# ScalarE's step in a tuned decoder block: the copy of the transposed probabilities moves between the halves of K and the halves of Q

## The chip, the cores and the metric

The kernel runs on one core of one Trainium2 chip. The metric is the device time of one execution in microseconds (us); shorter is better. The five engines work at the same time, each through its own list of instructions in order, and they wait for each other through semaphores: TensorE (PE, matmuls), VectorE (DVE), ScalarE (ACT, activations and copies), GpSimd (POOL) and SyncE (SP, here only DMAs).

## The reference, cut to what matters

One pre-norm decoder layer over `x` of 4 x 256 x 256: grouped attention with block selection, then a cross-attention whose probabilities stand in for its output, then a routed feed-forward.

```python
x = x + attn(layernorm(x))      # 16 heads, 4 groups of K and V, D = 128, RoPE
#   q, k, v = projections; q, k rotated: [x1*cos - x2*sin, x2*cos + x1*sin]
#   gate = mean of k over each chunk of 32 keys, times q; the top 4 chunks of 8 stay
#   probs = softmax(masked scores * D**-0.5);  o = probs @ v;  o @ wo
x = x + xattn(ctx, ctx, masks, layernorm(x))   # softmax(scores * layernorm(x)), masked
x = x + ffn(layernorm(x))       # one of 32 masked experts for each token, by argmax of a router
```

## The kernel before, in words

The attention runs as 32 steps: 4 batches `b` of 8 steps `l`, `v = 8b + l`. A step treats two heads of a group of four, so two steps share one K. The first and the last batch are written out; batches 1 and 2 are a loop on each engine. Weights and activations are split in a high and a low part (`w_hi`, `w_lo`, `xnT_hi`, `xnT_lo`, `oT_hi`, `oT_lo`), so that three products in a reduced type make up a full one. The order on each engine is written by hand; nothing is scheduled by a program.

The steps are a pipeline over the engines. Step `l`, by its lines:

- PE: `scores(v)` (L989 to L992) into a PSUM bank; then the projections for step `l+2`, K (L967, even steps alone) and Q (L974); `transpose_probs(v-1)` (L1000, six transposes); `output(v-2)` (L1020, 12 products); `weigh(v-1)` (L1009 and L1010), which needs the transposed probabilities in SBUF. In step 0 it ends with the two V projections (L980). In step 5 it also transposes the normed rows of the next batch (L917, before L1000), and in step 7 it works on the rows of the batch before (L917, L1109).
- ACT, before the change: the halves of K and of Q (`halves`, L384 and L385: the projection's upper and lower half copied, exchanged, from PSUM to `qs`), in step 5 the copy of the next batch's normed rows (L424), the copy of the transposed probabilities `pT` (L429), the four exponentials with their sums (L434, L436), the high part of the weighed values (L378), the four normalisations (L450, L451). Step 0 adds the values (L460); steps 3 and 7 add exponentials of the batch before (`post_act`, L468 and L477).
- DVE: the choice of chunks and the row minima (`softmax_max`, L509 to L645), which release the exponentials; the cosine part of K and then Q (`times_cos`, L509), which waits for the halves since both read the same PSUM bank; the reciprocals (L650), which wait for the exponentials; `ot_lo` (L509), which waits for L378; sums over K's chunks (L583); then work of another batch: splits of weights (`split_lo`, L538, batch 0), the next batch's normed rows (L544 in step 3, L552 in step 4), and the rows of the batch before (`post_dve`).
- POOL: the sine part (L278) as soon as the halves are there, the sum with the cosine part (L281), for K and then for Q; then one expert's masked weights (L329), 512 columns.

A projection of PE waits until the bank that it overwrites has been read by ACT and by DVE. So the first V projection (L980) of step 0 waits for the cosine part of that step's K. The transposes of step `v` wait for the normalisations of step `v-1`. `USES` names what a step projects:

```python
USES = {0: ["K", "Q", "V0", "V1"], 1: ["Q"], 2: ["K", "Q"], 3: ["Q"],
        4: ["K", "Q"], 5: ["Q"], 6: ["K", "Q"], 7: ["Q"]}
```

After the last step follow the last batch's rows, the routing, and 32 experts' products on the sorted rows, all as a tail.

Of the kernel before, what the change touches and what calls it, by code (L numbers as in the profile page):

```python
# [40 lines left out]
def program(nc, x, ctxT, smask, kmask, wq, wk, wv, wo, xw, ffw, ffscale, masks, tables, consts, causal, out, scratch):  # L41
# [15 lines left out]
    with ExitStack() as ctx:  # L57
# [142 lines left out]
        def use(b, l, name):  # L200

            return PRE + N_USE * b + USE0[l] + USES[l].index(name)

        def bank(l, name):
            return (PRE + USE0[l] + USES[l].index(name)) % 2

        def rope(b, l, name):

            return PRE + N_ROPE * b + ROPE0[l] + (0 if name == "K" or l % 2 else 1)

        def need(eng, s, n):

            if not isinstance(n, int) or n > 0:
                eng.wait_ge(s, n)
# [153 lines left out]
        def _(act):  # L368
# [4 lines left out]
            def split_hi(i):  # L373
                act.wait_ge(weight_loaded[i], 16)
                nc.scalar.activation(w_hi[:, i, :], raw[SLICES[i]], ACT.Copy).then_inc(w_hi_ready, 1)

            def copy_ot(dst, s_):
                nc.scalar.activation(dst, ot[:, :], ACT.Copy).then_inc(s_, 1)  # L378

            def halves(i, r, n_, bk, width):  # L380
                act.wait_ge(proj_filled, n_ + 1)
                need(act, rotation_done, r - 1)
                src = proj[:, bk, 0:width * S].rearrange("p (h s) -> p h s", h=width)
                nc.scalar.activation(swap[0:64, i % 2, 0:width, :], src[64:128], ACT.Copy)  # L384
                nc.scalar.activation(swap[64:128, i % 2, 0:width, :], src[0:64], ACT.Copy).then_inc(proj_read_by_act, 1)  # L385
# [24 lines left out]
            def body(b, first, last):  # L410
                for l in range(STEPS):
                    v = b * STEPS + l
                    def swaps():
                        if not (last and l >= 6):
                            for name in USES[l]:
                                if name in ("K", "Q"):
                                    i = PRE + ROPE0[l] + (0 if name == "K" or l % 2 else 1)
                                    halves(i, rope(b, l, name), use(b, l, name), bank(l, name), 1 if name == "K" else 2)
                    if not first and l == 7:
                        post_act(b - 1, 6)  # L420
                    swaps()
                    if l == 5 and not last:
                        act.wait_ge(xnT_in_bank, b + 2)
                        nc.scalar.activation(xnT_hi[:, :, :].rearrange("p k s -> p (k s)"), proj[:, bank(6, "K"), :], ACT.Copy).then_inc(xnT_hi_ready, 1)  # L424
                    if not (first and l == 0):
                        act.wait_ge(probsT_in_bank, v)
                        need(act, product_in_bank, v - 1)
                        qq = (l - 1) % 2
                        nc.scalar.activation(pT[:, :, :], sc[:, 2 * qq:2 * qq + 2, 0:384], ACT.Copy).then_inc(probsT_ready, 1)  # L429
                    need(act, probsT_in_bank, v)  # L430
                    q = l % 2
                    for h in range(2):
                        act.wait_ge(row_min_ready, 2 * v + h + 1)
                        nc.scalar.activation(probs[:, h, 0:P], sc[:, 2 * q + h, 0:P], ACT.Exp, bias=nm[q][:, h:h + 1],  # L434
                                             scale=-1.0, accum_out=sums[q][:, h:h + 1])
                        last_i = nc.scalar.activation(probs[:, h, P:384], sc[:, 2 * q + h, P:384], ACT.Exp,  # L436
                                                      bias=nm[q][:, 2 + h:3 + h], scale=-1.0, accum_out=sums[q][:, 2 + h:3 + h])
                    last_i.then_inc(exp_ready, 1)

                    def product_hi():  # L440

                        act.wait_ge(product_in_bank, v)
                        need(act, output_added, v - 1)
                        copy_ot(oT_hi[:, :, :].rearrange("p k s -> p (k s)"), oT_hi_ready)

                    if not (first and l == 0) and not (last and l == 7):
                        product_hi()
                    act.wait_ge(recips_ready, v + 1)
                    for h in range(2):
                        nc.scalar.activation(probs[:, h, 0:P], probs[:, h, 0:P], ACT.Copy, scale=rsum[q][:, h:h + 1])  # L450
                        last_i = nc.scalar.activation(probs[:, h, P:384], probs[:, h, P:384], ACT.Copy, scale=rsum[q][:, 2 + h:3 + h])  # L451
                    last_i.then_inc(probs_ready, 1)
                    if last and l == 7:
                        product_hi()
                    if first and l in LATE_HI:
                        split_hi(LATE_HI[l])
                    if l == 0:
                        for i, name in enumerate(("V0", "V1")):
                            act.wait_ge(proj_filled, use(b, 0, name) + 1)
                            nc.scalar.activation(values[:, i, :], proj[:, bank(0, name), :], ACT.Copy).then_inc(proj_read_by_act, 1)  # L460
                    if not first and l != 6 and not (last and l == 7):
                        post_act(b - 1, l)

            def post_act(p, l):
                if l == 3:
                    act.wait_ge(cross_max_ready, p + 1)
                    for t in range(TT):
                        i = nc.scalar.activation(post[:, t, :], post[:, t, :], ACT.Exp, bias=xnm[:, t:t + 1],  # L468
                                                 accum_out=xsum[:, t:t + 1])
                    i.then_inc(cross_exp_ready, 1)  # L470
                if l == 6:
                    act.wait_ge(x2T_in_bank, p + 1)
                    copy_ot(post[:, :, :].rearrange("p k s -> p (k s)"), x2T_ready)
                if l == 7:
                    act.wait_ge(expert_ready, p + 1)
                    for t in range(TT):
                        i = nc.scalar.activation(logit[:, t, :], logit[:, t, :], ACT.Exp, bias=lnm[:, t:t + 1],  # L477
                                                 accum_out=lsum[:, t:t + 1])
                    i.then_inc(logit_exp_ready, 1)

            batches(act, body)
            V = B * STEPS
            act.wait_ge(probsT_in_bank, V)
# [745 lines left out]
```

## Time and profile before

| | |
|---|---|
| time, median of 3 runs | 368.66 us (368.62 to 368.94) |
| the profiled execution | 369.12 us, span 367.3 us |
| busy share of the span | PE 81%, DVE 65%, ACT 62%, POOL 51% |
| mean granted TensorE clock | 0.931 (1.00 from 30 to 283 us) |
| the four batches of steps | from about 28 to 283 us; the tail is the rest |

The busy share of PE counts pipelined matmuls, so it is not a share of its peak. The times in a timeline are microseconds from the span's start; a row gives the start, the duration, the engine and the line. "[0.33 <-ACT pp L429]" behind a row says that the engine stood idle that long before it, and what ended the wait. The profiled execution took 0.46 us more than the median run.

### The profile page before, as it was taken

The numbers are of one execution on the slowest core, as the hardware profiler recorded it, in microseconds if no ns is written. First come the engines' busy times: TensorE is split into PE (matmuls) and PEld (weight loads), VectorE is DVE, ScalarE is ACT, GpSimd is POOL, SyncE is SP. The second block draws the span as 40 slices with busy tenths as digits, with TensorE's granted clock in tenths as the row PEclk, the third lists the DMA queues.
The fourth block names the chain that finished last, engine by engine and source line by source line (L and its number), as shares of the span: only waits on it lengthen the run. The fifth ranks groups of instructions, "written<-read, shape, count | busy, mean of one in ns | idle before, by whom it ended". The sixth has DMA issues, their size and how long they took to land.

```text
span 367.3 us, 7062 instructions
## 1 busy us (share of the span) xinstructions
PE 298.0 (81%) x2054; PEld 254.8 (69%) x2056; DVE 237.5 (65%) x869; ACT 226.0 (62%) x617; POOL 187.4 (51%) x192
## 2 busy tenths in 40 slices
PE   8897999899999899999989999999885034566640
PEld 3576988888888788888888898898774023244430
DVE  3667578754568786576878756686736554187890
ACT  3878998788687878868787886878692110210000
POOL 4556677677368656466865645685700206100054
PEclk9999999999999999999999999999999555589975
DMA  7991060632000000000000000000000002400011
GB/s 246 381 338 37 3 114 3 114 60 58 2 0 3 1 2 1 0 0 0 0 0 0 0 2 3 0 4 0 2 1 1 0 0 80 156 2 1 0 43 71
DMA packets 6250, 15.85 MB, mean 43 GB/s; under 512 B 784, under 2 KB 3024, under 8 KB 6224
## 3 DMA queue, kind: packets, MB, share of 16 engines
q0 software_dynamic: 2192, 7.15, 8.4%
q1 hardware_dynamic: 3184, 7.36, 5.6%
q10 hardware_dynamic: 848, 1.03, 0.9%
q8 instruction: 12, 0.20, 0.2%
q14 instruction: 14, 0.11, 0.1%
HBM read 17.60 MB, written 2.13 MB: 54 GB/s over the span
## 4 chain that ended last, share of the span: by engine, by line
PE 41%; DVE 21%; ACT 16%; issue 12%; DMA 4%; POOL 3%; DVEq 2%; SPq 0%; ACTq 0%
PE banks L974 8%; PE banks L1009 7%; PE banks L991 5%; ACT pp L429 4%; PE banks L1020 3%; PE banks L980 3%; PE banks L1010 3%; ACT qs L385 3%; PE banks L989 3%; ACT oT_hi L378 2%; DVE pp L509 2%; DMA experts<-in_wq_dram 2%; PE banks L1000 2%; POOL scratch_rows L355 2%; PE banks L967 2%
## 5 line engine op out<-in xcount | busy, mean ns | idle before, releaser
L278 POOL TENSOR_TENSOR qs<-qs,tab_sb 128x512 f32<-128x512 f32 (+1 forms) x48 | 53.8, 1120 | 42.3 <-ACT qs L385 42.3
L1009 PE MATMUL banks<-pp,values 128*128 128x256 f32 x128 | 40.7, 400 | 7.9 <-ACT pp L429 6.4
L281 POOL TENSOR_TENSOR qs<-qs 128x512 f32<-128x512 f32 x32 | 41.6, 1300 | 9.4 <-DVE qs L509 5.2
L384 ACT ACTIVATE qs<-banks 64x512 f32<-64x512 f32 (+1 forms) x48 | 25.1, 523 | 29.9 <-PE banks L974 26.0
L991 PE MATMUL banks<-kt,qs 128*128 128x264 f32 x128 | 42.5, 414 | 0.0
L329 POOL TENSOR_TENSOR experts<-experts,tern_h 128x512 f16<-128x512 f16 (+1 forms) x32 | 39.9, 1248 | 1.8 <-DVE tern_h L620 1.8
L1020 PE MATMUL banks<-w_hi,oT_hi 128*128 128x256 f32 x128 | 38.3, 299 | 1.9 <-DVE oT_lo L509 1.9
L1020 PE MATMUL banks<-w_lo,oT_hi 128*128 128x256 f32 x128 | 35.6, 278 | 0.0
L1020 PE MATMUL banks<-w_hi,oT_lo 128*128 128x256 f32 x128 | 35.5, 277 | 0.0
L509 DVE TENSOR_TENSOR oT_lo<-banks,oT_hi 128x512 fp32r<-128x512 f32 x32 | 22.1, 691 | 16.0 <-ACT oT_hi L378 16.0
L451 ACT ACTIVATE pp<-pp,small 128x256 f32<-128x256 f32 x64 | 32.2, 503 | 0.0
L1158 PE MATMUL banks<-experts,pp 128*128 x156 | 21.0, 285 | 12.3 <-DVE pp L509 11.4
L436 ACT ACTIVATE pp<-banks,small 128x256 f32<-128x256 f32 x64 | 30.6, 478 | 0.0
L650 DVE RECIPROCAL small<-small 128x4 f32<-128x4 f32 x32 | 5.7, 178 | 37.5 <-ACT pp L436 37.5
L645 DVE CUSTOM_DVE_ANT_1 banks<-banks,small 128x256 f32<-128x256 f32 x64 | 26.1, 449 | 5.8 <-DVE small L641 5.8
L361 POOL DMA_INDIRECT out_dram<-xscore,tok_u x8 | 8.7, 1082 | 40.3 <-DVE xscore L509 39.4
L1000 PE MATMUL banks<-con_all,pp 128*128 128x128 f32 x192 | 26.5, 274 | 2.6 <-ACT pp L451 2.6
L974 PE MATMUL banks<-xnT_hi,w_hi 128*128 128x256 f32 x128 | 27.1, 293 | 1.6 <-issue 0.8
L434 ACT ACTIVATE pp<-banks,small 128x128 f32<-128x128 f32 x64 | 23.5, 367 | 7.9 <-DVE small L645 7.8
L1009 PEld LDWEIGHTS banks<-pp,values 128*128 128x128 f32 x128 | 19.3, 190 | 12.7 <-ACT pp L429 9.7
L270 POOL TENSOR_TENSOR small<-small,con_all 128x2 f32<-128x2 f32 x12 | 2.3, 195 | 49.9 <-DVE small L547 49.9
L1158 PEld LDWEIGHTS banks<-experts,pp 128*128 128x128 f16 x156 | 14.2, 100 | 18.7 <-issue 15.8
(173 smaller groups left out, 901.3 us busy)
## 6 DMA issues: line engine op xcount, KB each, us to landing
experts<-in_masks_dram POOLq DMA_DIRECT2D x8, 512.0 KB, 6.7
experts<-in_wq_dram SPq DMA_DIRECT2D x4, 512.0 KB, 12.9
experts<-in_wo_dram SPq DMA_DIRECT2D x2, 512.0 KB, 12.5
spill<-in_wo_dram SPq DMA_DIRECT2D x2, 512.0 KB, 13.2
rows<-in_x_dram SPq DMA_DIRECT2D x1, 768.0 KB, 13.5
xscore<-scratch_rows SPq DMA_DIRECT2D x2, 264.0 KB, 3.6
xscore<-scratch_rows ACTq DMA_DIRECT2D x2, 264.0 KB, 3.9
experts<-in_wk_dram SPq DMA_DIRECT2D x1, 512.0 KB, 4.6
```

The lines of the kernel that those rows point to most:

```text
L278: nc.gpsimd.tensor_tensor(sw, sw, (sin_sb if width == 1 else sinq_sb)[:, :].unsqueeze(1).to_broadcast([P, width, S]), ALU.mult).then_inc(s ...
L281: nc.gpsimd.tensor_tensor(dst, dst, sw, ALU.add).then_inc(rotation_done, 1)
L329: nc.gpsimd.tensor_tensor(e_ap, e_ap, tern_h[:, :], ALU.mult).then_inc(experts_ready, 1)
L436: last_i = nc.scalar.activation(probs[:, h, P:384], sc[:, 2 * q + h, P:384], ACT.Exp, bias=nm[q][:, 2 + h:3 + h], scale=-1.0, accum_out=su ...
L451: last_i = nc.scalar.activation(probs[:, h, P:384], probs[:, h, P:384], ACT.Copy, scale=rsum[q][:, 2 + h:3 + h])
L509: return nc.vector.tensor_tensor(out_, a, b_, op)
L974: i = mm(proj[:, bk, h * S:(h + 1) * S], w(f"Q{g}", a)[:, kc * 512 + hh * D:kc * 512 + (hh + 1) * D], (xnT_hi if c == 0 else xnT_lo)[:, kc ...
L991: mm(bk[:, P:P + S + NCH], qt[:, q, h, P:S], kt[:, g % 2, :], start=True, stop=False)
L1000: i = nc.tensor.transpose(sc[:, 2 * q + h, n * P:(n + 1) * P], probs[:, h, n * P:(n + 1) * P], id_sb[:, :])
L1009: mm(ot[:, h * S:(h + 1) * S], values[:, 0, g * D:(g + 1) * D], pT[:, h, 0:S], start=True, stop=False)
L1020: i = mm(y[:, t, :], (oT_hi, oT_lo)[a][:, h, t * P:(t + 1) * P], w(f"O{l // 2}", c)[:, hh * H:(hh + 1) * H], start=(l == 0 and h == 0 and ...
L1158: i = mm(sums_flat[:, bass.ds(cols[k], H)], stage_x[:, k, part, kc, :], experts[:, bass.ds(exs[k], 1), kc, :].rearrange("p a n -> p (a n)" ...
```

## The change

Within ScalarE's step, the halves of Q move behind the copy of the transposed probabilities. The halves of K stay ahead of it. No instruction is added or removed, and no other engine's list changes.

```diff
-                    def swaps():
+                    def swaps(which):
                         if not (last and l >= 6):
                             for name in USES[l]:
-                                if name in ("K", "Q"):
+                                if name == which:
                                     i = PRE + ROPE0[l] + (0 if name == "K" or l % 2 else 1)
                                     halves(i, rope(b, l, name), use(b, l, name), bank(l, name), 1 if name == "K" else 2)
                     if not first and l == 7:
                         post_act(b - 1, 6)
-                    swaps()
+                    swaps("K")
                     if l == 5 and not last:
                         act.wait_ge(xnT_in_bank, b + 2)
...
                         nc.scalar.activation(pT[:, :, :], sc[:, 2 * qq:2 * qq + 2, 0:384], ACT.Copy).then_inc(probsT_ready, 1)
+                    swaps("Q")
                     need(act, probsT_in_bank, v)
```

ScalarE in an odd step without a neighbour's work (batch 0, step 7), from the halves to the exponentials, before; the part behind a row in brackets is what the instruction waits for:

```order
L384 ACTIVATE qs<-banks 64x512 [waits rotation_done,proj_filled]
L385 ACTIVATE qs<-banks 64x512
L429 ACTIVATE pp<-banks 128x768 [waits product_in_bank,probsT_in_bank]
L434 ACTIVATE pp,small<-banks,small 128x128 [waits row_min_ready,probsT_in_bank]
L436 ACTIVATE pp,small<-banks,small 128x256
```

The same place after the change (lines from 430 on have moved by one):

```order
L429 ACTIVATE pp<-banks 128x768 [waits product_in_bank,probsT_in_bank]
L384 ACTIVATE qs<-banks 64x512 [waits rotation_done,proj_filled]
L385 ACTIVATE qs<-banks 64x512
L435 ACTIVATE pp,small<-banks,small 128x128 [waits row_min_ready,probsT_in_bank]
L437 ACTIVATE pp,small<-banks,small 128x256
```

The copy, which waits for PE's transposes, now stands ahead of the two halves, which wait for PE's projection alone; the exponentials stay last.

ScalarE in step 5 of the looped batches after the change, where the copy of the next batch's normed rows (L424) comes in; REGISTER_ALU rows count semaphores of the loop:

```order
L424 ACTIVATE xnT_hi<-banks 128x512 [waits xnT_in_bank]
L429 ACTIVATE pp<-banks 128x768 [waits product_in_bank,probsT_in_bank]
L381 REGISTER_ALU
L214 REGISTER_ALU [waits proj_filled]
L384 ACTIVATE qs<-banks 64x512 [waits rotation_done]
L385 ACTIVATE qs<-banks 64x512
```

Before, L384 and L385 stood ahead of L424 there; now both copies precede them.

## Rows read from the trace of the kernel before

**Rows 1.** The page's part 4: the chain that ended last, by line.
```profile
PE banks L974 8%; PE banks L1009 7%; PE banks L991 5%; ACT pp L429 4%; PE banks L1020 3%; PE banks L980 3%; PE banks L1010 3%; ACT qs L385 3%; PE banks L989 3%; ACT oT_hi L378 2%; DVE pp L509 2%; DMA experts<-in_wq_dram 2%; PE banks L1000 2%; POOL scratch_rows L355 2%; PE banks L967 2%
```

**Rows 2.** Who waited for whom: us in total, times, longest us.
```profile
PE banks L1009 <- ACT pp L429: 6.4, 12, 1.6
```

**Rows 3.** Timeline of PE, batch 2, step 2, and the next step's transposes.
```profile
169.47 0.81 PE L1000 MATMUL banks<-con_all,pp 128*128 128x128 f32 x6
...
171.38 0.28 PE L1020 MATMUL banks<-w_hi,oT_lo 128*128 128x256 f32 x1
171.83 0.70 PE L1009 MATMUL banks<-pp,values 128*128 128x256 f32 x2 [0.17 <-ACT pp L429]
...
176.46 0.82 PE L1000 MATMUL banks<-con_all,pp 128*128 128x128 f32 x6
```

**Rows 4.** Timeline of ACT, the same step.
```profile
169.74 0.59 ACT L384 ACTIVATE qs<-banks 64x512 f32<-64x512 f32 x1 [0.67 <-PE banks L974]
...
170.97 0.81 ACT L429 ACTIVATE pp<-banks 128x768 f32<-128x768 f32 x1
171.67 0.36 ACT L434 ACTIVATE pp<-banks,small 128x128 f32<-128x128 f32 x1
...
174.92 0.50 ACT L451 ACTIVATE pp<-pp,small 128x256 f32<-128x256 f32 x1
```

**Rows 5.** Timeline of PE, batch 1, step 7, and V in batch 2, step 0.
```profile
144.63 0.85 PE L1000 MATMUL banks<-con_all,pp 128*128 128x128 f32 x6
...
146.62 0.28 PE L1020 MATMUL banks<-w_hi,oT_lo 128*128 128x256 f32 x1
146.74 0.59 PE L1009 MATMUL banks<-pp,values 128*128 128x256 f32 x2
...
155.67 0.71 PE L980 MATMUL banks<-w_hi,xnT_hi 128*128 128x512 f32 x2
```

**Rows 6.** Timeline of ACT, batch 1, step 7.
```profile
145.52 0.81 ACT L429 ACTIVATE pp<-banks 128x768 f32<-128x768 f32 x1 [0.23 <-PE banks L1000]
...
147.71 0.22 ACT L436 ACTIVATION_READ_ACCUMULATOR pp<-banks,small 128x1 f32 x1
148.24 0.60 ACT L378 ACTIVATE oT_hi<-banks 128x512 fp32r<-128x512 f32 x1 [0.31 <-PE banks L1010]
```

**Rows 7.** Timelines of DVE and PE: K's cosine part in steps 0; V in batch 3.
```profile
154.66 0.42 DVE L509 TENSOR_TENSOR kt<-banks,tab_sb 128x256 f32<-128x256 f32 x1
...
218.73 0.42 DVE L509 TENSOR_TENSOR kt<-banks,tab_sb 128x256 f32<-128x256 f32 x1
...
220.10 0.71 PE L980 MATMUL banks<-w_hi,xnT_hi 128*128 128x512 f32 x2
```

**Rows 8.** Timeline of DVE, batch 1, steps 2 and 4.
```profile
108.96 0.18 DVE L650 RECIPROCAL small<-small 128x4 f32<-128x4 f32 x1 [1.25 <-ACT pp L436]
...
125.95 1.50 DVE L552 TENSOR_SCALAR xnrow<-rows,small 128x256 f32 x2
```

**Rows 9.** Timelines of PE, POOL and DVE, batch 0, steps 3 to 5.
```profile
48.90 0.82 PE L1000 MATMUL banks<-con_all,pp 128*128 128x128 f32 x6
...
50.81 0.28 PE L1020 MATMUL banks<-w_hi,oT_lo 128*128 128x256 f32 x1
51.18 0.70 PE L1009 MATMUL banks<-pp,values 128*128 128x256 f32 x2
...
50.38 1.29 POOL L278 TENSOR_TENSOR qs<-qs,tab_sb 128x512 f32<-128x512 f32 x1 [1.40 <-ACT qs L385]
...
53.23 1.15 POOL L329 TENSOR_TENSOR experts<-experts,tern_h 128x512 f16<-128x512 f16 x1
...
54.03 1.44 DVE L538 TENSOR_TENSOR w_lo<-spill,w_hi 128x1024 fp32r<-128x1024 f32 x1
...
65.23 0.66 PE L917 MATMUL banks<-con_all,xnrow 128*128 128x128 f32 x4 [1.64 <-DVE xnrow L552]
```

**Rows 10.** All of line 538, the split of weights: ns, least, median and most.
```profile
L538 DVE TENSOR_TENSOR w_lo<-experts,w_hi x8: 1205/1226/2284, 7.5 to 47.4; 128x1024 fp32r<-128x1024 f32 x8
```

## The prediction, made before the changed kernel was run

> **What bounds the kernel now.** I read the chain that ended last first, then the list of waits, then the timelines of PE, ACT and DVE side by side for one plain step and for the steps with extra work. The chain runs mostly through PE, but the copy of the transposed probabilities holds 4% of the span and the second half of Q 3% [rows 1]. The list of waits says where: PE's weighing waits for that copy, 6.4 us over 12 steps [rows 2], in smaller pieces than the list shows in others. A plain step shows why. PE ends its transposes at 169.47 + 0.81 = 170.28 and its output products at 171.38 + 0.28 = 171.66, and starts to weigh at 171.83 [rows 3]. ACT could copy from 170.3 on, but is in the halves of Q (169.74 to 170.94) and starts the copy at 170.97 [rows 4].
>
> That is not the only bound. The normed rows of the next batch come from DVE (L552), and in batch 0, step 5, PE stands still 1.64 us for them [rows 9]; in batch 1 they end at 125.95 + 1.50 = 127.45 [rows 8]. They stand at the end of a chain on DVE that starts with the reciprocals of step 2, and those waited 1.25 us for ACT's exponentials [rows 8]. So from step 2 to step 5 the exponentials and DVE set the end, and in the other steps PE.
>
> **What a step gains on PE.** How late is the weighing? In batch 1, step 7, where the copy was early, weighing starts at 146.74, 0.16 us before the modelled end of the last output product (146.62 + 0.28 = 146.90) [rows 5]. Against that, the plain step of batch 2 loses 171.83 - 171.66 + 0.16 = 0.33 us [rows 3], and the one of batch 0 loses 51.18 - 51.09 + 0.16 = 0.25 us [rows 9]; I take 0.33 in the loop and 0.25 outside it. After the change the copy starts 0.04 us behind the transposes (as in step 7: 145.52 against 144.63 + 0.85 [rows 5, 6]), at 170.32, and ends at 171.13, well before 171.50: the whole gap goes.
>
> **What a step pays on ACT.** The exponentials now stand behind copy and halves. The next instruction starts 0.70 us after the copy's start (170.97 to 171.67), and two halves take 1.23 us (169.74 to 170.97) [rows 4]. So they start at 170.32 + 0.70 + 1.23 = 172.25 and not at 171.67: 0.58 us later against PE's transposes. What covers this in a plain step: the probabilities are ready at 174.92 + 0.50 = 175.42, and the next transposes start at 176.46 [rows 3, 4], so 1.04 us of room, of which 0.33 goes to PE's own gain and 0.58 to this. There the gain stands. Queued behind the halves are the sine part on POOL and the cosine part of Q on DVE. Both move back, the cosine still ahead of reciprocals that wait for the exponentials anyway. The halves of K keep their place, so K's part moves only with DVE.
>
> **The sum, as a lag against the time before.** I follow it from one batch's normed rows (step 5) to the next, since PE's lead at that point is lost if DVE is not early too.
>
> - Batch 0. By step 3 PE leads by about 0.85 us: 0.25 from step 2 and some 0.6 from step 1, where no output products stand between transposes and weighing, so that PE gets the whole move of the copy (170.97 to 170.32 in the plain step; an estimate). Copy in step 3 at 48.90 + 0.82 - 0.85 + 0.04 = 48.91, halves from 49.61 to 50.84. Today they end just ahead of POOL's sine part at 50.38, which so starts about 0.55 us later [rows 9]. From there to the expert's product L329 today's 2.85 us hold 2 x 1.29 of work (the second is L281, put down as long as L278 here) [rows 9], so up to 0.27 of waiting that can take in a part: L329 moves back by 0.28 to 0.55 us; I take 0.40. DVE's split of weights L538 starts at 54.03, while L329 runs to 54.38, and takes 1.44 us where alone it takes 1.2 [rows 9, 10]: it loses 0.22 us today, and 0.62 after. In the timeline DVE shows no idle time from there to step 4's row minima, the exponentials then wait for those, and the normed rows end 0.40 us later. Lag in step 5: +0.40. PE's lead is gone.
> - Batch 1. PE gains in steps 6, 7, 0 and 1: 2 x 0.25 + 2 x 0.33 = 1.16. Step 2's transposes lead by 0.76, its exponentials by 0.18, and that goes through DVE to step 5: -0.18.
> - Batch 1, step 7. Today the halves are hidden behind PE's router products and transposes: ACT then stands idle 0.23 us until the copy at 145.52 [rows 6]. There is no gap to gain, since weighing was not late, and the exponentials move by the full 1.23 us. They end today at 147.93, and the copy of the weighed values starts at 148.24 because it waits for PE [rows 6]; after, at 147.93 + 1.23 + 0.06 = 149.22, 0.98 later (0.06 is my estimate of the spacing behind the exponentials). DVE and ACT then hand the router's logits to and fro in series, and only then does DVE start step 0. So K's cosine part ends 0.98 us later than 155.08 [rows 7], and the first V projection starts at 155.08 + 0.98 + 0.05 = 156.11 against 155.67 [rows 5]: +0.44 to the lag that was there. PE's gain of step 0 is inside this.
> - Batch 2: -0.18 + 0.44 - 0.33 (step 1) + 0.58 (exponentials of step 2) = +0.51 at step 5.
> - Batch 3: V has more room, 220.10 - 219.15 = 0.95 us instead of 0.59 [rows 5, 7], so step 7 of batch 2 leaves 0.98 + 0.05 - 0.95 = +0.08. Then -0.25 and +0.58: 0.51 + 0.41 = +0.92. No Q is projected in the last two steps, and the rest follows DVE's chain to the end.
>
> Sum: +0.9 us. The profiled execution would go from 369.12 (span 367.3) to 370.0; on the runs' median of 368.66 that is **369.6 us**.
>
> Unknown are the collisions of POOL and DVE. The row shows 0.22 us lost for an overlap of 0.35. The Trainium skill ("SBUF — State Buffer", Who interferes with whom) says that a VectorE instruction with two SBUF inputs and a GpSimd instruction that reads SBUF exclude each other, and the second waits for the whole first one; by that rule the split would lose all of 0.75 us, the lag in batch 0 would be +0.53, and the time 369.8. The row agrees only in part, since some of the overlap is hidden.
>
> My bounds, from rows: without a later collision batch 0 gives -0.3 (only PE's lead and the exponentials' lag), and each of batches 1 to 3 may give back another 0.3 where the copy of the weighed values no longer waits for weighing (that wait is up to 0.31 us [rows 6]); that is 368.66 + 0.9 - 0.7 - 0.9 = 368.0. With every L329 pushed into a DVE instruction by 0.4 us once a batch, and 0.55 in the place of 0.40, it is 368.66 + 0.9 + 0.15 + 1.2 = 370.9.
>
> **Rivals.**
>
> - *The gaps go and stay gone* (faster). PE is the busiest engine, its gap repeats in most steps, and the change removes it. If DVE's chain from step 2 to 5 has 0.6 us of room per batch, the exponentials' lag costs nothing. Then batches 1 to 3 keep 1.16 + 0.33 + 0.25 less about 0.5 for V: some 1.2 us, 367.5 us. For it: the room of 1.04 us in plain steps. Against it: L650's wait on ACT. It decides at 0.6 us of room. The Trainium skill ("Perfetto Trace Analysis", Identifying the Most-Contended Engine and Optimization Strategy) advises to find the gaps on the busiest engine and make what blocks them start sooner; by that rule this rival would win, and the rows agree about the gap, not about the whole. Chance 0.20.
> - *No change that can be measured.* Gain and bill cancel within 0.2%, 0.74 us, about the least that a measurement of this kernel can tell from none: 368.7 to 369.3, if batch 0 collides little. Chance 0.28.
> - *ACT becomes the bound in every odd step* (slower by more). Copy at 0.85 after the transposes' start, then 0.70, 1.23 and the 3.75 from the exponentials to the ready probabilities (171.67 to 175.42), is 6.53 us; PE needs 176.46 - 169.47 - 0.33 = 6.66 [rows 3, 4]. That is 0.13 us of room, less the semaphore. If it is overrun by 0.1 us in 14 odd steps, 1.4 us are added: 371.0. Chance 0.12, within slower.
> - *The forecast, +0.9*, with its neighbours over 0.2%: 0.40.
>
> Slower 0.40 + 0.12 = 0.52, same 0.28, faster 0.20. The range from 367.7 to 371.2 holds the bounds and most of both outer rivals.
>
> **What the profile after would show.** Right: PE's wait for the copy ahead of L1009 shrinks from 6.4 us to under 2; exponentials of plain steps start about 2.8 us after the transposes' start instead of 2.2; the V projections of steps 0 in batches 2 and 3 wait for K's cosine part; L917 in step 5 waits longer for L552. Wrong: L552 of batch 1 ends more than 0.5 us earlier than 127.45 (DVE had room), L538 of batch 0 is not longer, or V does not wait.

## The result, and the profile after

The changed kernel took 374.42 us (median of 4, 372.63 to 375.19) against 368.8 us for the kernel before, run beside it (368.62 to 369.27). The ratio is 1.0147, 95% interval 1.0113 to 1.0182: slower by 5.6 us, where 0.9 were forecast. In the profiled execution the span went from 367.3 to 372.2 us. From line 430 on, lines have moved by one.

The page's busy times and row of granted clock:

```profile
span 372.2 us, 7062 instructions
PE 296.7 (80%) x2054; PEld 255.7 (69%) x2056; DVE 242.1 (65%) x869; ACT 225.8 (61%) x617; POOL 188.9 (51%) x192
PEclk9999999699999999999999999999999655589975
```

Nothing was added, yet DVE is busy for 242.1 us instead of 237.5: its instructions became longer. And the clock row has a 6 in its eighth slice, where the kernel before stands at full speed up to the tail. The chain by line, which answers to [rows 1]:

```profile
PE banks L975 6%; ACT pp L437 5%; PE banks L1021 4%; ACT pp L435 4%; PE banks L992 3%; PE banks L981 3%; PE banks L1001 3%; ACT oT_hi L378 3%; DVE w_lo L539 3%; DVE post L553 2%; PE banks L1010 2%; DMA experts<-in_wq_dram 2%; DVE pp L510 2%
```

PE's weighing (L1009 before) and the copy L429, with 7% and 4% then, have given way to the exponentials (L435, L437) and DVE's split (L539). The list of waits (in total, times, longest), which answers to [rows 2]:

```profile
ACT pp L429 <- PE banks L1001: 27.0, 21, 3.1
PE banks L918 <- DVE xnrow L553: 7.2, 4, 3.7
PE banks L1001 <- ACT pp L452: 4.7, 5, 3.5
PE banks L1010 <- ACT pp L429: 4.4, 4, 1.2
```

So the small gap left most steps: weighing waits 4 times instead of 12. In its place stand two long waits of PE, for DVE's normed rows and for ACT's normalised probabilities (L452). The first is in batch 0, step 5; PE's timeline there:

```profile
62.17 0.40 PE L975 MATMUL banks<-xnT_hi,w_lo 128*128 128x256 f32 x2
66.30 1.11 PE L918 MATMUL banks<-con_all,xnrow 128*128 128x128 f32 x4 [3.73 <-DVE xnrow L553]
67.20 1.49 PE L1001 MATMUL banks<-con_all,pp 128*128 128x128 f32 x6
```

PE stands still for 3.73 us where it stood for 1.64 [rows 9] (of the 2.09 us more, 0.92 are DVE's later rows, as shown below; the rest is what PE had gained), and then works slowly: six transposes take 1.49 us, where 0.82 is usual. The windows of the same stretch (each window and its length, the busy time of PE, PEld, DVE, ACT and POOL, then the granted clock):

```profile
64.00:66.00 2.00, 0.00 (x0) 0.00 (x0) 2.00 (x3) 0.00 (x0) 2.00 (x2) 0.87 0.02 4
66.00:68.00 2.00, 1.70 (x8) 1.71 (x9) 1.64 (x11) 0.55 (x1) 0.91 (x2) 0.50 0.45 41
70.00:72.00 2.00, 2.00 (x9) 1.82 (x9) 0.69 (x1) 1.96 (x9) 1.16 (x1) 0.50 1.05 211
72.00:74.00 2.00, 2.00 (x15) 1.78 (x14) 0.37 (x2) 1.32 (x6) 1.86 (x3) 0.92 0.36 70
```

The granted clock fell from 1.00 to 0.50 (2.4 to 1.2 GHz) while PE stood still, and came back in the window from 72; the kernel before is at 1.00 here throughout. How the stop came about shows on DVE and POOL, which answer to [rows 9]. DVE's splits and normed rows, then POOL's masking:

```profile
54.43 2.08 DVE L539 TENSOR_TENSOR w_lo<-spill,w_hi 128x1024 fp32r<-128x1024 f32 x1
62.80 1.96 DVE L539 TENSOR_TENSOR w_lo<-spill,w_hi 128x1024 fp32r<-128x1024 f32 x1
64.68 1.56 DVE L553 TENSOR_SCALAR xnrow<-rows,small 128x256 f32<-128x256 f32 x2
```

```profile
48.38 2.15 POOL L329 TENSOR_TENSOR experts<-experts,tern_h 128x512 f16<-128x512 f16 x1
51.58 1.30 POOL L278 TENSOR_TENSOR qs<-qs,tab_sb 128x512 f32<-128x512 f32 x1
54.26 1.18 POOL L329 TENSOR_TENSOR experts<-experts,tern_h 128x512 f16<-128x512 f16 x1
63.64 2.13 POOL L329 TENSOR_TENSOR experts<-experts,tern_h 128x512 f16<-128x512 f16 x1
```

The split at 54.43 ends at 56.51, the masking at 54.26 + 1.18 = 55.44; 1.07 us lie between, near the 1.2 that a split takes alone. It got through little of its work while POOL masked. The normed rows end at 66.24; in the kernel before they end at 63.62 + 1.56 = 65.18:

```profile
63.62 1.56 DVE L552 TENSOR_SCALAR xnrow<-rows,small 128x256 f32<-128x256 f32 x2
```

In the traces that follow I give the lag of a kernel: the start of PE's transposes in a step, less the same in the kernel before, less how far the first V projection stood apart (27.25 us before; executions differ there by up to 0.4 us). A minus is a lead. Each entry is worked out from two rows of the timelines:

```
                       b0 s5   b0 s6   b1 s2   b1 s5   b2 s5   b3 s6   b3 s7   clock at 0.50 near
changed                +1.33   +3.78   +2.23   +3.01   +3.81   +5.16   +5.14   66-72
e1 late batches        -0.01   -0.01   -0.90   -0.11   +0.71   +2.03   +3.46   264-270
e2 first batch         +0.93   +2.54   +1.91   +1.93   +1.92   +1.94   +1.94   67-70
e3 fill                +0.92   +0.91   -0.66   -0.06   +0.72   +2.17   +3.56   264-270
e4 picked              +0.01   +0.01   -1.55   -0.80   -0.89   -0.60   -0.61   none
e5 two fills           +0.93   +0.93   -0.62    0.00   +0.81   +2.36   +2.36   none
e8 before, short masks -1.03   -1.03   -1.05   -1.01   -1.02   -1.03   -1.03   none
e9 short masks         -0.96   +0.66   -0.92   -0.11   +0.73   +2.10   +2.66   65-69, 267-270
e10 step 7             +0.03   +0.03   -1.55   -0.76   +0.06   +0.90   +0.89   none
e11 step 2             +0.02   +0.01   -1.55   +0.51   +1.64   +1.83   +1.83   123-126, 187-191
e12 steps 3, 4, 5      +0.03   +0.03   -1.55   -0.77   -0.81   +0.06   +1.88   263-269
e13 before, masks late -1.07   -1.07   -1.07   -2.06   -2.73   -3.06   -3.07   none
e14 masks late         -0.76   +0.85   -0.73   -1.60   -1.18   -0.30   +0.24   65-69, 263-267
e15 picked, masks late -1.05   -1.04   -2.62   -3.04   -3.70   -4.24   -4.24   none
```

### The profile page after: what moved, and what is told of

Same layout as the page of the kernel before. It is cut to its first block, busy times and chain, and to the rows that moved or that the text cites. A ratio compares the mean times of both kernels' runs of the same rounds, so it can differ in the third digit from the quotient of the medians.

```text
span 372.2 us, 7062 instructions
## 1 busy us (share of the span) xinstructions
PE 296.7 (80%) x2054; PEld 255.7 (69%) x2056; DVE 242.1 (65%) x869; ACT 225.8 (61%) x617; POOL 188.9 (51%) x192
## 3 DMA queue, kind: packets, MB, share of 16 engines
q10 hardware_dynamic: 848, 1.03, 0.9%
HBM read 17.60 MB, written 2.13 MB: 53 GB/s over the span
## 4 chain that ended last, share of the span: by engine, by line
PE 31%; DVE 27%; ACT 18%; issue 13%; DMA 4%; POOL 3%; DVEq 2%; ACTq 0%; SPq 0%
PE banks L975 6%; ACT pp L437 5%; PE banks L1021 4%; ACT pp L435 4%; PE banks L992 3%; PE banks L981 3%; PE banks L1001 3%; ACT oT_hi L378 3%; DVE w_lo L539 3%; DVE post L553 2%; PE banks L1010 2%; DMA experts<-in_wq_dram 2%; DVE pp L510 2%; DVE oT_lo L510 2%; POOL scratch_rows L355 2%
## 5 line engine op out<-in xcount | busy, mean ns | idle before, releaser
L1010 PE MATMUL banks<-pp,values 128*128 128x256 f32 x128 | 39.3, 389 | 4.4 <-ACT pp L429 4.4
L329 POOL TENSOR_TENSOR experts<-experts,tern_h 128x512 f16<-128x512 f16 (+1 forms) x32 | 41.1, 1285 | 1.8 <-DVE tern_h L621 1.8
L429 ACT ACTIVATE pp<-banks 128x768 f32<-128x768 f32 x31 | 25.2, 813 | 27.3 <-PE banks L1001 27.0
L510 DVE TENSOR_TENSOR qs<-banks,tab_sb 128x512 f32<-128x512 f32 x32 | 22.0, 686 | 22.1 <-ACT qs L385 22.1
L452 ACT ACTIVATE pp<-pp,small 128x256 f32<-128x256 f32 x64 | 33.2, 519 | 0.0
L1001 PE MATMUL banks<-con_all,pp 128*128 128x128 f32 x192 | 27.6, 281 | 4.8 <-ACT pp L452 4.7
L437 ACT ACTIVATE pp<-banks,small 128x256 f32<-128x256 f32 x64 | 30.2, 472 | 0.0
L435 ACT ACTIVATE pp<-banks,small 128x128 f32<-128x128 f32 x64 | 23.4, 366 | 10.0 <-DVE small L646 9.4
L1011 PEld LDWEIGHTS banks<-pp,values 128*128 128x128 f32 x128 | 24.5, 192 | 3.5
L451 ACT ACTIVATE pp<-pp,small 128x128 f32<-128x128 f32 x64 | 26.5, 415 | 0.5 <-DVE small L651 0.5
```

What stands on the lines that cost most here:

```text
L329: nc.gpsimd.tensor_tensor(e_ap, e_ap, tern_h[:, :], ALU.mult).then_inc(experts_ready, 1)
L510: return nc.vector.tensor_tensor(out_, a, b_, op)
L1001: i = nc.tensor.transpose(sc[:, 2 * q + h, n * P:(n + 1) * P], probs[:, h, n * P:(n + 1) * P], id_sb[:, :])
L1010: mm(ot[:, h * S:(h + 1) * S], values[:, 0, g * D:(g + 1) * D], pT[:, h, 0:S], start=True, stop=False)
```

## The experiments

**Which batches.** e1 and e2 give the new order to batches 1 to 3 alone, or to batch 0 alone:

```diff
-                    swaps("K")
+                    late_q = not first          # e2: late_q = first
+                    swaps("K")
+                    if not late_q:
+                        swaps("Q")
...
-                    swaps("Q")
+                    if late_q:
+                        swaps("Q")
                     need(act, probsT_in_bank, v)
```

> New order in batches 1 to 3 alone, batch 0 as before. Theory (the loss is mostly batch 0: exponentials and the split of weights later there, PE idle 3.73 us ahead of L918, then 6.8 us at a granted clock of 0.50): batch 0 ends as before, the clock stays at 1.00 around 65 us, and what is left is what the changed kernel's lag grew after that place, from +3.92 at step 6 of batch 0 to +5.30 at the end, less the 0.66 that steps 6 and 7 of batch 0 gained there: +1.4 to +2.0, 370.1 to 370.8 us. Rival (the loss is spread over all batches by the exponentials' lag, and the clock is a symptom without a price): about three quarters of 5.6 us, 372.5 to 373.5.

> New order in batch 0 alone. Theory: batch 0 as in the changed kernel, with the idle time ahead of L918 and the fall of the clock to 0.50; the lag at the end of batch 0 (+3.3) stays: 371.5 to 372.5 us. Rival (spread over all batches): a quarter of 5.6 us, about 370.

e1 took 372.63 us, ratio 1.0092 (1.006 to 1.0124); e2 370.91 us, ratio 1.006 (1.0034 to 1.0086). By the times alone the rival would have had it (372.5 to 373.5, and about 370), and e2 missed the theory's 371.5 to 372.5; the traces tell more. In e2 the lag is +0.93 at step 5 and +2.54 one step on, with the clock at 0.50 in between: 1.6 us are the clock's. In e1 the lag at step 6 of batch 3 is +2.03, some 370.9 us by itself; then a fall of the clock that I had not thought of adds 1.4 by step 7, and 0.5 more by the transposes behind it (275.13 before, 278.95 in e1). So it is luck that the two bills add up to the whole (0.92 and 0.60 against 1.47%): e1 has a fall in batch 3 that the changed kernel's trace lacks, and the changed kernel's fall in batch 0 is longer than e2's.

**Without the stop.** e3 puts 14 idle products of 512 columns where PE would stand still in batch 0, step 5; e5 adds 16 of 384 columns ahead of the transposes of batch 3, step 6; e6 gives both to the kernel before:

```diff
-                        pe.wait_ge(normed_rows_ready, b + 2)
...
+                        if first:
+                            for _ in range(14):
+                                mm(proj[:, bank(6, "K"), :], idle_bf[:, 0:P], idle_bf, start=True, stop=True)
+                        pe.wait_ge(normed_rows_ready, b + 2)
...
+                    if last and l == 6:
...
+                        for _ in range(16):
+                            mm(proj[:, bank(4, "Q"), 0:384], id_bf[:, :], ...)
```

> The changed kernel with 14 products of 512 columns on zeros in PE's idle time ahead of L918 in step 5 of batch 0 (3.0 of the 3.7 us idle); their results are overwritten. Theory: the clock stays at 1.00, and the part of the lag that grew from +1.48 at step 5's transposes to +3.92 at step 6 goes: 2.0 to 2.5 us less than the changed kernel, 371.9 to 372.4 us. Rival (the clock has no price, the lag there comes from the exponentials behind the halves): 374.4, as the changed kernel, or slower by the added work.

> The changed kernel with PE kept busy at both places where it idles over 3 us: 14 products on zeros ahead of L918 in step 5 of batch 0, and 16 products of 384 columns ahead of the transposes of step 6 of batch 3; their results are overwritten. Theory (lag of the exponentials of about 2.1 us at the end, as the first fill's trace shows ahead of the second place, and two possible falls of the clock on top): granted clock 1.00 through all steps, 370.5 to 371.1 us, runs within 0.7 us of each other. Rival (the second place is no clock matter but the lag itself): 372.5 to 373.5, as with the first fill alone.

> The kernel before with the same two fills. PE there idles 1.6 us at each place, so the fills of about 3 and 2.7 us should delay PE by 1 to 1.5 us at each; the second lies on the chain to the end. Theory: no gain from the clock, since it does not fall there: 369.5 to 370.5 us. Rival (the fills help whatever the order, by a clock that falls before too): under 368.5.

e3 took 372.95 us, 1.0101 (1.0072 to 1.0131); e5 371.33 us, 1.0069 (1.0043 to 1.0094); e6 370.25 us, 1.0043 (1.0026 to 1.0061). e6 came as expected; e3 and e5 lie above what they were to take, and the runs of e5 lie 1.8 us apart and not 0.7. Work that is of no use made the changed kernel faster by 0.78%, 2.9 us, and the kernel before slower. In e3 the clock stays at 1.00 in batch 0, and falls in batch 3 behind the other long wait, here PE's row:

```profile
265.39 1.54 PE L1001 MATMUL banks<-con_all,pp 128*128 128x128 f32 x6 [3.46 <-ACT pp L452]
```

In e5 it falls nowhere up to the tail. Windows of e5 at the two places:

```profile
66.00:68.00 2.00, 1.56 (x14) 1.56 (x15) 1.64 (x12) 0.81 (x2) 1.05 (x2) 1.00 0.54 43
264.00:266.00 2.00, 1.13 (x8) 0.50 (x6) 1.67 (x4) 1.84 (x5) 2.00 (x3) 1.00 0.00 0
```

So the slow clock is a bill of its own, and 2.4 us of lag (e5) are left without it, as the trace shows them batch by batch.

**POOL's masking against DVE.** e7 (with both fills), e8 (the kernel before) and e9 (the changed kernel alone) cut the masking of steps 1 to 4 of batch 0 to two columns, so four experts' weights stay unmasked:

```diff
-                    nc.gpsimd.tensor_tensor(e_ap, e_ap, tern_h[:, :], ALU.mult)...
+                    if first and 1 <= l <= 4:
+                        nc.gpsimd.tensor_tensor(e_ap[:, 0:2], e_ap[:, 0:2], tern_h[:, 0:2], ALU.mult)...
+                    else:
...
```

> The changed kernel with both fills and with the products of POOL's L329 cut from 512 to 2 columns in steps 1 to 4 of batch 0, which leaves four experts' weights unmasked. Theory (in batch 0 the split of weights on DVE waits for L329, which the later halves push into it): the splits of steps 1 and 3 fall from 2.1 to about 1.2 to 1.4 us, and the lag at step 5 of batch 0 from +0.87 to between -0.3 and +0.1. Rival (the lag comes from the exponentials alone): it stays over +0.6.

> The kernel before with the same cut in L329, a control for the kernel with short masks. Theory: the splits of steps 2 and 3 fall from 1.56 and 1.44 to 1.22 us, the normed rows of step 5 come 0.2 to 0.5 us earlier, less than in the changed kernel (about 1 us). Rival: as much earlier as there.

> The changed kernel with the expert masking of steps 1 to 4 of batch 0 cut to two columns, and no idle products (four experts' weights stay unmasked). Theory, that the later lag of batch 0 is POOL's masking L329 running into DVE's split and scaling: without it DVE's normed rows of step 5, batch 0, end within 0.3 us of those of the control e8 (63.14 + 0.77 = 63.91), where they end 1.06 us apart with the full masks (66.24 against 65.18); PE waits for them less than 2.5 us instead of 3.73, the granted clock stays at 1.00 in steps 5 and 6 of batch 0, and the lag behind e8 at the end is what batches 1 to 3 leave: 1.3 to 1.8 us, a time of 369.0 to 369.8. Rival, that the collisions cost both orders the same and the lag comes from ACT's later exponentials alone: the rows end 0.8 us or more after those of e8, PE waits over 3 us, the clock falls again, and the time is 371 or more.

e7 took 370.11 us and e8 367.83 us (one run each); e9 372.41 us, 1.0066 (1.0038 to 1.0095). At first e7 seemed to speak against the theory, since its transposes in step 5 stood 0.9 us behind those of e8; but PE was then in the fill, which ended after the rows. DVE's rows decide, of e8 and then of e9:

```profile
61.74 1.47 DVE L541 TENSOR_TENSOR w_lo<-spill,w_hi 128x1024 fp32r<-128x1024 f32 x1
63.14 0.77 DVE L555 TENSOR_SCALAR xnrow<-rows,small 128x256 f32<-128x256 f32 x2
```

```profile
61.86 1.72 DVE L542 TENSOR_TENSOR w_lo<-spill,w_hi 128x1024 fp32r<-128x1024 f32 x1
63.49 0.77 DVE L556 TENSOR_SCALAR xnrow<-rows,small 128x256 f32<-128x256 f32 x2
```

The normed rows end at 63.91 and 64.26; with 27.01 and 27.30 for the first V projection they are 0.06 apart. With the full masks they end at 65.18 and 66.24, 0.92 apart. So the lag of batch 0 is POOL's masking, as forecast. The order before pays for the masks too: e8 leads by 1.03 us from step 5 on, where 0.2 to 0.5 were expected. The rest of e9's expectation failed: PE, well ahead, still stops, and the clock falls all the same, and again in batch 3. PE's row and the window behind it in e9:

```profile
64.32 0.66 PE L921 MATMUL banks<-con_all,xnrow 128*128 128x128 f32 x4 [2.01 <-DVE xnrow L556]
```

```profile
66.00:68.00 2.00, 2.00 (x11) 2.00 (x11) 1.17 (x5) 1.95 (x3) 0.00 (x0) 0.50 1.08 211
```

**Which steps.** e4 keeps the new order only in steps without a forecast bill; e10, e11 and e12 add one group of steps each to it:

```diff
+                    late_q = l in (0, 1, 6) and not (first and l < 6) or first and l == 7     # e4
+                                                                     or not first and l == 7  # e10
+                                                                     or not first and l == 2  # e11
+                                                                     or not first and l in (3, 4, 5)  # e12
```

> New order only where the room covers the exponentials' lag and a gap stands on PE: steps 6 and 7 of batch 0, and 0, 1 and 6 of the later batches. Theory: gains of 2 x 0.25 and 2 x 0.33 before step 2 of batch 1 stay, since exponentials of step 2 keep their place, and 0.3 to 0.6 more in each of batches 2 and 3; no V waits longer, the clock does not fall: 1.2 to 2.3 us faster than before, 366.4 to 367.5. Rival (DVE's chain bounds all batches whatever PE does): as before, 368.7.

> The picked steps of e4 plus step 7 of batches 1 and 2 in the new order. Theory, the forecast's term that step 7 is all bill: the exponentials of step 7 come 1.2 us later, K's cosine part and the first V projection of batch 2 start 0.4 us or more later than with e4 (154.70), and the transposes of step 5, batch 2, stand 0.3 to 0.6 us further back than with e4 (-0.71); batch 3 adds 0.1 to 0.4; time 368.9 to 369.4. Rival, that the room before the first V projection takes it in: step 5 of batch 2 within 0.15 us of e4, time as e4, 368.5.

> The picked steps of e4 plus step 2 of batches 1 to 3 in the new order. Theory, the forecast's term that the exponentials of step 2 hand their lag on to step 5 whole: exponentials of step 2 0.7 us later than with e4, the transposes of step 5 0.6 us further back than with e4 in each batch (about 0.0 in the place of -0.61, -0.71 and -0.42), time 369.1 to 369.4. Rival, that DVE loses it there anyway, since with e4 its scaling of the rows of batch 1, step 2, takes 2.25 us instead of 1.60 beside POOL's masking: step 5 within 0.2 us of e4, time 368.4 to 368.7.

> The picked steps of e4 plus steps 3, 4 and 5 of batches 1 to 3 in the new order. Theory, as the forecast had it, that these steps cost nothing in batches 1 and 2, because their exponentials wait for DVE's row minima anyway: step 5 within 0.2 us of e4 there; but in batch 3, where the forecast had nothing and the changed kernel lost 0.7 us between the exponentials of step 2 and those of step 5, the end comes 0.3 to 0.8 us later than with e4; time 368.8 to 369.3. Rival, that each step adds the lag of its exponentials: step 5 of batches 1 and 2 0.6 us or more further back than with e4, time 370 or more. Other rival, no bill in any: time as e4.

e4 took 368.5 us, 0.9987 (0.9971 to 1.0004): no difference that can be told, where 1.2 to 2.3 us were expected. PE leads by 1.55 us in step 2 of batch 1 and has 0.80 left in step 5. e10 took 370.32 us, 1.0024 (1.0002 to 1.0046). Against e4 its step 5 of batch 2 stands 0.95 us back, the end 1.5; so step 7 costs, more than the theory had, and no room takes it in. PE's first V projection of batch 2, in e4 and then in e10:

```profile
154.70 0.71 PE L985 MATMUL banks<-w_hi,xnT_hi 128*128 128x512 f32 x2
```

```profile
155.16 0.73 PE L985 MATMUL banks<-w_hi,xnT_hi 128*128 128x512 f32 x2 [0.47 <-DVE kt L514]
```

Only e10 waits for K's cosine part (`kt`). Less where the first V projection stood (27.43 and 26.99), it starts 0.90 us later than in e4.

e11 took 371.11 us, 1.0049 (1.0019 to 1.0079), a miss for both theories. The exponentials of step 3, batch 1, stand at -0.82 as in e4 (-0.81), so what step 2 costs was lost there anyway. But PE stops longer in step 4 than in e4 (1.63 us), and the clock falls; PE's row of the stop, and a window behind it:

```profile
121.75 0.70 PE L1014 MATMUL banks<-pp,values 128*128 128x256 f32 x2 [2.04 <-ACT pp L432]
```

```profile
124.00:126.00 2.00, 2.00 (x9) 1.54 (x8) 1.55 (x3) 1.79 (x5) 1.96 (x2) 0.50 0.00 0
```

e12 took 371.33 us, 1.0046 (1.0024 to 1.0068). Steps 3 to 5 cost nothing in batches 1 and 2, as expected, and 0.66 us in batch 3 (+0.06 against -0.60), before a fall of the clock adds 1.8. Most of the 0.66 is one instruction on two columns. DVE's L749 and POOL's masking in step 4 of batch 3, in e4 and then in e12:

```profile
254.20 0.16 DVE L749 TENSOR_SCALAR small<-small 128x2 f32<-128x2 f32 x1
253.18 1.16 POOL L329 TENSOR_TENSOR experts<-experts,tern_h 128x512 f16<-128x512 f16 x1
```

```profile
254.08 0.73 DVE L749 TENSOR_SCALAR small<-small 128x2 f32<-128x2 f32 x1
253.62 1.16 POOL L329 TENSOR_TENSOR experts<-experts,tern_h 128x512 f16<-128x512 f16 x1
```

In e12 it starts 0.70 us before the masking ends (253.62 + 1.16 = 254.78) and ends 0.03 after it. POOL is later there because the halves of Q are.

**The masks elsewhere.** e13 (the kernel before), e14 (the changed one) and e15 (e4) do all the masking, but move that of steps 2, 3 and 4 of batch 0 and of steps 2, 4 and 5 of the later batches to other steps:

```diff
-                    e_ap = experts[:, bass.ds(b * STEPS + l, 1), :, :]...
...
+                    late = {0: (0,), 1: (1,), 5: (2, 5), 6: (3, 6), 7: (4, 7)} if first else {0: (0,), 1: (1, 2), 3: (3,), 6: (6,), 7: (4, 5, 7)}
+                    for e in late.get(l, ()):
+                        e_ap = experts[:, bass.ds(b * STEPS + e, 1), :, :]...
...
```

> The kernel before, with POOL's masking taken out of steps 2, 3 and 4 of batch 0 (done in steps 5, 6 and 7) and out of steps 2, 4 and 5 of the later batches (done in steps 1 and 7): all experts are masked. The control for the next two. In batch 0 the transposes of step 5 come 1.0 us sooner, as in e8; in batches 1 to 3 DVE's scaling of the rows in step 4 falls from 1.50 us to about 0.8, but PE's own work ends only about 0.7 us ahead of its transposes there, so step 5 gains little more: 0 to 0.4 us in each batch. Time 366.6 to 367.8.

> The changed kernel with the same masks moved. Theory, that the masking across DVE's scaling and splits turns PE's lead into stops: DVE's scaling falls to about 0.8 us in step 4 and 1.6 or less in step 2, its normed rows end 0.7 us sooner in every batch, PE's stop ahead of the transposes of step 5 is under 2 us, the granted clock stays at 1.00 to the end of batch 2, and the time is 368.0 to 369.5. Rival, that ACT's later exponentials alone set the pace: the gain on the changed kernel without a fall of the clock (371.3) is only the 1.0 us of batch 0, and PE still stops 2 us or more in step 5: 370.0 to 371.5, with a fall of the clock up to 373.

> The picked steps of e4 with the same masks moved. Theory (masking): what e4 lost between step 2 and step 5 of each batch, 0.7 us of a lead of 1.4, stays, and batch 0 gains its 1.0: the lag at step 5 is -2.0 in batch 1 and -2.5 to -3.0 in batches 2 and 3, time 365.5 to 366.6, which beats the kernel before and the control e13. Rival: the lead is lost as in e4 (exponentials of step 3 at the same distance behind those of the control), time 367.0 to 367.6, as the control.

e13 took 365.88 us, 0.9919 (0.9892 to 0.9947); e14 368.72 us, 0.9997 (0.9979 to 1.0016); e15 364.46 us, 0.9884 (0.9861 to 0.9907), the best of all. DVE's normed rows of batch 1 in e15, and PE's transposes of them:

```profile
123.15 0.73 DVE L559 TENSOR_SCALAR xnrow<-rows,small 128x256 f32 x2
124.61 0.60 PE L924 MATMUL banks<-con_all,xnrow 128*128 128x128 f32 x4
```

The rows take 0.73 us instead of 1.50 [rows 8] and end 0.73 us ahead of PE's transposes. But no wait of PE for them is listed in batch 1 of the kernel before either. The wait listed there is for the copy in step 4:

```profile
122.78 0.70 PE L1009 MATMUL banks<-pp,values 128*128 128x256 f32 x2 [0.90 <-ACT pp L429]
127.67 0.65 PE L917 MATMUL banks<-con_all,xnrow 128*128 128x128 f32 x4
118.03 0.71 DVE L740 TENSOR_SCALAR small<-small 128x2 f32<-128x2 f32 x1
```

That copy stands behind ACT's exponentials of the batch before, and those wait for L740, again an instruction on two columns. In e13 it is short, since it starts behind the masking of step 3, and the wait is 0.23 us. e14 lies in the range expected of it, e13 and e15 below theirs. In the order before, moving the masks so gained more than I expected (2.8 us against the kernel before).

e15 leads its control by 1.55 us in step 2 of batch 1 (-2.62 against -1.07) and by 1.0 at both step 5s; e4 led by 0.80 and 0.89. So moving these masks saves about 0.2 of the 0.75 us that e4 lost on the way. The rest goes in step 4, where e15 waits for the copy 0.55 us longer than e13. DVE's instruction, POOL's masking of step 3, which was not moved in the later batches, and PE's wait, in e15 and then in e13:

```profile
115.25 0.70 DVE L747 TENSOR_SCALAR small<-small 128x2 f32<-128x2 f32 x1
114.75 1.17 POOL L331 TENSOR_TENSOR experts<-experts,tern_h 128x512 f16 x1
119.98 0.70 PE L1016 MATMUL banks<-pp,values 128*128 128x256 f32 x2 [0.78 <-ACT pp L434]
```

```profile
116.79 0.17 DVE L742 TENSOR_SCALAR small<-small 128x2 f32<-128x2 f32 x1
115.54 1.16 POOL L331 TENSOR_TENSOR experts<-experts,tern_h 128x512 f16 x1
120.99 0.70 PE L1011 MATMUL banks<-pp,values 128*128 128x256 f32 x2 [0.23 <-ACT pp L431]
```

In e15 the instruction ends 0.03 us after the masking (115.95 and 115.92) and takes 0.53 us longer than in e13. So by these rows masking explains the rest too; no run moved that of step 3.

With these masks moved the new order in all steps still costs 0.8% (e14 against e13). That is no price of the order alone: the clock falls twice in e14, where it was expected to stay at 1.00 to the end of batch 2, and the masking of step 1 of batch 0 still lies across a split (2.12 us).

## Why the prediction was wrong

- *The failed step: "Lag in step 5: +0.40. PE's lead is gone."* I took a wait of PE as neutral: PE loses its lead, no more. But PE's lead turns many small gaps into one stop, in batch 0 of 3.73 us instead of 1.64, and the clock falls behind it. In the trace that is 2.85 us: +2.45 from +1.33 to +3.78, and 0.4 that lie in the +1.33 already, since the fall began during the stop (e2 and e3, at full clock there, have +0.93). The ratios of the changed kernel and e5 (1.0147 and 1.0069) give 2.9 us. No term of the sum had it, nor either bound.
- *Size of batch 0.* The mechanism is right (e9), the size not: +0.92 in the place of +0.40. I moved the masking by 0.40 us; it moved by 54.26 - 53.23 - 0.14 = 0.89. Most of that is the halves, which end 0.90 us later and not 0.55. The second half of Q in step 3, in the kernel before and then after:

```profile
49.70 0.59 ACT L385 ACTIVATE qs<-banks 64x512 f32<-64x512 f32 x1
```

```profile
50.74 0.59 ACT L385 ACTIVATE qs<-banks 64x512 f32<-64x512 f32 x1
```

  PE's lead in step 3 was 0.66 us and not 0.85, and the halves start 0.84 us behind the copy's start and not 0.70. The smaller part is POOL: its masking of step 2 lay across a split, took 2.15 us and ended at 50.53, and POOL then issued DMAs until 51.58, 0.25 us after the halves. And I priced the overlap too low. The Trainium skill ("SBUF — State Buffer", Who interferes with whom) says that the second instruction waits for the whole first one; I weighed it and took the row. The row was too little to go by: the split lost 0.22 us for an overlap of 0.35, and now 2.08 - 1.22 = 0.86 for one of 1.01, so all but some 0.14 each time, close to the rule. (My time by that rule should have read 369.7 us and not 369.8.)
- *Gaps on PE.* Right in kind. The wait for the copy fell from 6.4 to 4.4 us, not under 2. From step 5 of batch 0 to that of batch 1 the lag fell by 0.93 (e5; forecast 0.58), and up to step 2 by 1.55 (forecast 1.16).
- *Exponentials 0.58 us later.* They came 0.71 later. PE's transposes and ACT's rows of the plain step that [rows 3, 4] show before:

```profile
172.64 0.81 PE L1001 MATMUL banks<-con_all,pp 128*128 128x128 f32 x6
173.49 0.82 ACT L429 ACTIVATE pp<-banks 128x768 f32<-128x768 f32 x1 [0.83 <-PE banks L1001]
174.33 0.59 ACT L384 ACTIVATE qs<-banks 64x512 f32<-64x512 f32 x1
175.55 0.37 ACT L435 ACTIVATE pp<-banks,small 128x128 f32<-128x128 f32 x1
```

  The exponentials follow the transposes' start after 2.91 us instead of 171.67 - 169.47 = 2.20. The halves start 0.84 us behind the copy's start, where I had put the 0.70 of the exponentials. That step 2 hands its lag on to step 5 did not show: in e11 it was gone at the exponentials of step 3. And in batch 1 of the kernel before it was mainly the copy in step 4 that held PE, not the normed rows.
- *Step 7.* Right. The first V projection of batch 2 waits 0.48 us for K's cosine part:

```profile
159.31 0.73 PE L981 MATMUL banks<-w_hi,xnT_hi 128*128 128x512 f32 x2 [0.48 <-DVE kt L510]
```

  From step 5 of batch 1 to that of batch 2, e5 loses 0.81 us; the forecast had 0.69. e10 shows the step by itself, and costlier where PE comes sooner.
- *Batch 3.* +1.55 us (e5, from 0.81 to 2.36), not +0.41. Its last steps, which I had as DVE's chain at no cost, hold 0.66 of it (e12), again by POOL's masking. Step 7 of batch 2, put at +0.08, cost 0.55 in e10 against e4 (from 0.95 to 1.50). The two come near the whole error of 1.14, if runs with other orders may be added up.
- *The rivals.* "The gaps go and stay gone" falls: a fix for the gaps of the busiest engine made the kernel slower. e4 and e15 show what is true in it: PE's lead is there in steps where nothing late stands behind the exponentials, though e4 keeps too little of it to show in the time. "No change" falls by the interval. "ACT becomes the bound in every odd step" did not come: PE's transposes waited for ACT's normalisations five times, 4.7 us in all, of which 3.48 in one step of batch 3. The kernel is slower by more, as that rival had it, but for another reason.

Without the clock the sum was +2.4 instead of +0.9 (e5). By batches it was +0.93, -0.93, +0.81 and +1.55, where the forecast had +0.40, -0.58, +0.69 and +0.41: batch 3 is most of the error, and what batch 0 was short of, batch 1 gave back for the greater part. What stays open: which stops of PE end at the slow clock. In the changed kernel the wait of 3.48 us in batch 3 had no fall behind it, in e3 one of 3.46 had; e11 fell behind 2.04 and 2.02 and not behind 2.19. Open too is how often the clock fell in the executions that were not traced: the runs of e2 spread over 4.8 us, those of e4 over 1.4.

## What to carry to other kernels

An engine that gets ahead is not simply early: at the next thing that it must wait for it stands still in one piece, and on PE that can cost the clock for the work behind it, so look where the gained time will be spent as waiting. Where DVE and POOL share a stretch, look which pairs of instructions shut each other out. For those, price an overlap as nearly the whole of it, down to instructions on two columns, and ask of each moved instruction what it now lies across. Here moving the masks was worth 0.8%. The new order in chosen steps was worth 0.35% on top (e15 against e13), though the two intervals overlap with six runs each; in the traces the lead is 1.2 us at the end. The new order everywhere cost.

## What the hardware showed that I had not expected

- Idle products made the kernel faster: 30 of them, put into PE's stops, took the changed kernel from 1.0147 to 1.0069 of the time before.
- A DVE instruction on 128 x 2 elements took 0.73 us instead of 0.16 beside POOL's masking, and the scaling of 2 x 256 columns 1.50 us instead of 0.73. Not every pair collides: the cosine part of Q takes 0.68 or 0.69 us in every step, also beside POOL's sine part (from 51.23 in the kernel before, with POOL's row at 50.38 in [rows 9]).
- POOL loses as well: its masking takes 1.16 us alone, and 2.15 and 2.13 us where DVE's split was first.
